# First transfers of a decoder layer in 128 KB pieces, and TensorE's first products ordered by piece

## What was changed

x comes in four pieces of 128 KB, each with its own semaphore, two on either queue; the first head of Q comes in two pieces. Copies and subtractions of these go piece by piece. `project_first` takes its 24 products in another order, with a wait for every piece. K of pair 0 comes as two transfers, one to a head, is split by head, and has a function of its own, `project_first_keys`, which takes all 12 products of one head before the other. The idle products are 56 instead of 72. The arithmetic is the same. Shown without the declarations of semaphores.

```diff
@@ -24,7 +24,7 @@
 LAST = PAIRS - 1
 Q, K, V, G, O = PARTS = range(5)
 PROJ = 4
-XT_CUTS = 2
+XT_CUTS = 4
 RAW_SLOTS = 7
 SPLIT_SLOTS = 6
 CHUNKS = 8
@@ -46,7 +46,7 @@
 WO_PLACE = {LAST - 1: (LAST - 1, V), LAST: (LAST, Q)}
 U_PLACE = {LAST - 1: (LAST - 1, G), LAST: (LAST, K)}
 AHEAD_OF_LOADS = (1, 2)
-WARM_UP = 72
+WARM_UP = 56
 
 HI_ON_DVE = {(0, K), (0, V), (0, G)}
 
@@ -301,8 +303,12 @@
                     else:
                         sp.wait_ge(w_split, PROJ * before + part_before + 1)
                 if n == 0:
-                    sp.dma_start(xt[:, 2:KT, :], x_t[:, 2:KT, :]).then_inc(x_rest_in, 16)
-                if n:
+                    for kt in (2, 3):
+                        sp.dma_start(xt[:, kt, :], x_t[:, kt, :]).then_inc(x_in[kt], 16)
+                elif n == 1:
+                    sp.dma_start(part(0, K)[:, 0, :], w_pairs[0, :, K, 0, :]).then_inc(key_head_in, 16)
+                    sp.dma_start(part(0, K)[:, 1, :], w_pairs[0, :, K, 1, :]).then_inc(raw_in[1], 16)
+                else:
                     sp.dma_start(part(p, j), w_pairs[p, :, j, :, :]).then_inc(raw_in[n % RAW_SLOTS], 16)
 
             def load_chunk(c):
@@ -310,7 +316,9 @@
                     sp.wait_ge(terned, 2 * (c - FC_SLOTS) + 2)
                 sp.dma_start(wf[:, c % FC_SLOTS, :], w_ffn[c, :, :]).then_inc(wf_in[c], 16)
 
-            sp.dma_start(part(0, Q)[:, 0, :], w_pairs[0, :, Q, 0, :]).then_inc(first_in, 16)
+            for half in range(2):
+                c = slice(half * SEQ, (half + 1) * SEQ)
+                sp.dma_start(part(0, Q)[:, 0, c], w_pairs[0, :, Q, 0, c]).then_inc(first_in[half], 16)
             for p in range(PAIRS):
                 for j in range(PROJ):
                     load_part(p, j)
@@ -355,21 +363,47 @@
                     return last
 
                 pe.wait_ge(first_hi_ok, 1)
-                pe.wait_ge(x_hi_ok, 1)
-                products(hi, x_hi, 0, (0, 1))
-                pe.wait_ge(x_split, 1)
-                products(hi, x_lo, 0, (0, 1))
-                pe.wait_ge(x_hi_rest, 1)
-                products(hi, x_hi, 0, (2, 3))
+                for kt in (0, 1):
+                    pe.wait_ge(x_hi_ok, kt + 1)
+                    products(hi, x_hi, 0, (kt,))
+                for kt in (0, 1):
+                    pe.wait_ge(x_split, kt + 1)
+                    products(hi, x_lo, 0, (kt,))
                 pe.wait_ge(first_lo_ok, 1)
-                products(lo, x_hi, 0, range(KT))
+                products(lo, x_hi, 0, (0, 1))
+                pe.wait_ge(first_hi_ok, 2)
+                for kt in (2, 3):
+                    pe.wait_ge(x_hi_rest, kt - 1)
+                    products(hi, x_hi, 0, (kt,))
+                pe.wait_ge(first_lo_ok, 2)
+                products(lo, x_hi, 0, (2, 3))
                 pe.wait_ge(w_hi_ok, 1)
                 products(hi, x_hi, 1, range(KT))
-                pe.wait_ge(x_split, 2)
-                products(hi, x_lo, 0, (2, 3))
-                products(hi, x_lo, 1, range(KT))
+                pe.wait_ge(x_split, 3)
+                products(hi, x_lo, 1, (0, 1))
+                products(hi, x_lo, 0, (2,))
+                pe.wait_ge(x_split, 4)
+                products(hi, x_lo, 0, (3,))
+                products(hi, x_lo, 1, (2, 3))
                 pe.wait_ge(w_split, 1)
                 products(lo, x_hi, 1, range(KT)).then_inc(projected, 1)
+
+            def project_first_keys():
+
+                bank = projection_bank(0, K)
+                hi, lo = parts(0, K)
+                steps = [(head, m, kt) for head in range(2) for m in range(3) for kt in range(KT)]
+                for i, (head, m, kt) in enumerate(steps):
+                    if kt == 0 and m == 0:
+                        pe.wait_ge(w_hi_dve if head else key_head_hi, 1)
+                    if kt == 0 and m == 2 and head == 0:
+                        pe.wait_ge(key_head_lo, 1)
+                    if kt == 0 and m == 2 and head == 1:
+                        pe.wait_ge(w_split, 2)
+                    w, x = [(hi, x_hi), (hi, x_lo), (lo, x_hi)][m]
+                    last = mm(bank[:, head * SEQ:(head + 1) * SEQ], w[:, head, kt * P:(kt + 1) * P], x[:, kt, :],
+                              start=i == 0, stop=i == len(steps) - 1)
+                last.then_inc(projected, 1)
 
             def project(p, j, halves=range(2)):
 
@@ -497,8 +531,10 @@
                     mix(0)
                 if p in GAMMA_IN:
                     gamma_bound(GAMMA_IN[p])
-                project(p, K)
+                if p:
+                    project(p, K)
                 if p == 0:
+                    project_first_keys()
                     project(0, V)
                     project(0, G)
                     scores(0)
@@ -803,13 +839,17 @@
                 act.wait_ge(thr_ok, 6 if k == 0 else 9)
                 fn(tern[:, c, s], wf[:, c % FC_SLOTS, s], ACT.Sign, scale=-1.0, bias=thr[:, k, 0:1]).then_inc(signed, 1)
 
-            act.dma_start(xt[:, 0:2, :], x_t[:, 0:2, :]).then_inc(x_in, 16)
+            for kt in (0, 1):
+                act.dma_start(xt[:, kt, :], x_t[:, kt, :]).then_inc(x_in[kt], 16)
             act.dma_start(part(0, Q)[:, 1, :], w_pairs[0, :, Q, 1, :]).then_inc(raw_in[0], 16)
 
-            act.wait_ge(first_in, 16)
-            fn(parts(0, Q)[0][:, 0, :], part(0, Q)[:, 0, :], ACT.Copy).then_inc(first_hi_ok, 1)
-            act.wait_ge(x_rest_in, 16)
-            fn(x_hi[:, 2:KT, :], xt[:, 2:KT, :], ACT.Copy).then_inc(x_hi_rest, 1)
+            for half in range(2):
+                c = slice(half * SEQ, (half + 1) * SEQ)
+                act.wait_ge(first_in[half], 16)
+                fn(parts(0, Q)[0][:, 0, c], part(0, Q)[:, 0, c], ACT.Copy).then_inc(first_hi_ok, 1)
+            for kt in (2, 3):
+                act.wait_ge(x_in[kt], 16)
+                fn(x_hi[:, kt, :], xt[:, kt, :], ACT.Copy).then_inc(x_hi_rest, 1)
             split_hi(0, Q)
 
             act.wait_ge(small_in, 16)
@@ -1081,21 +1121,35 @@
                     ALU.min).then_inc(terned, 1)
 
 
-            dve.wait_ge(x_in, 16)
-            v.tensor_copy(x_hi[:, 0:2, :], xt[:, 0:2, :]).then_inc(x_hi_ok, 1)
-            dve.wait_ge(x_hi_ok, 1)
-            tt(x_lo[:, 0:2, :], xt[:, 0:2, :], x_hi[:, 0:2, :].bitcast(F32), ALU.subtract).then_inc(x_split, 1)
+            def split_x(kt):
+                tt(x_lo[:, kt, :], xt[:, kt, :], x_hi[:, kt, :].bitcast(F32), ALU.subtract).then_inc(x_split, 1)
+
             first, first_hi, first_lo = part(0, Q), *parts(0, Q)
-            dve.wait_ge(first_hi_ok, 1)
-            tt(first_lo[:, 0, :], first[:, 0, :], first_hi[:, 0, :].bitcast(F32), ALU.subtract).then_inc(first_lo_ok, 1)
-            dve.wait_ge(x_hi_rest, 1)
-            tt(x_lo[:, 2:KT, :], xt[:, 2:KT, :], x_hi[:, 2:KT, :].bitcast(F32), ALU.subtract).then_inc(x_split, 1)
+            for kt in (0, 1):
+                dve.wait_ge(x_in[kt], 16)
+                v.tensor_copy(x_hi[:, kt, :], xt[:, kt, :]).then_inc(x_hi_ok, 1)
+                dve.wait_ge(x_hi_ok, kt + 1)
+                split_x(kt)
+            for half in range(2):
+                c = slice(half * SEQ, (half + 1) * SEQ)
+                dve.wait_ge(first_hi_ok, half + 1)
+                tt(first_lo[:, 0, c], first[:, 0, c], first_hi[:, 0, c].bitcast(F32),
+                   ALU.subtract).then_inc(first_lo_ok, 1)
+            for kt in (2, 3):
+                dve.wait_ge(x_hi_rest, kt - 1)
+                split_x(kt)
             dve.wait_ge(small_in, 16)
             ts(neg_slope[:, :], slope_in, -1.0, None, ALU.mult).then_inc(dve_const, 1)
             dve.wait_ge(w_hi_ok, 1)
             tt(first_lo[:, 1, :], first[:, 1, :], first_hi[:, 1, :].bitcast(F32), ALU.subtract).then_inc(w_split, 1)
-            for j in (K, V):
-                split_w(0, j)
+            keys, keys_hi, keys_lo = part(0, K), *parts(0, K)
+            for head, (hi_done, lo_done) in enumerate(((key_head_hi, key_head_lo), (w_hi_dve, w_split))):
+                dve.wait_ge(raw_in[1] if head else key_head_in, 16)
+                v.tensor_copy(keys_hi[:, head, :], keys[:, head, :]).then_inc(hi_done, 1)
+                dve.wait_ge(hi_done, 1)
+                tt(keys_lo[:, head, :], keys[:, head, :], keys_hi[:, head, :].bitcast(F32),
+                   ALU.subtract).then_inc(lo_done, 1)
+            split_w(0, V)
             ts(normw_half[:, :], normw, 0.5, None, ALU.mult).then_inc(dve_const, 1)
             ts(neg_u[:, :], fst, -1.0, -U_CAP, ALU.mult, ALU.max).then_inc(bias_ok, 1)
             dve.wait_ge(bias_ok, 1)
```

More of the change, by code:

```diff
@@ L180, in decoder_layer @@
         raw_in = [sem(f"raw_in{s}") for s in range(RAW_SLOTS)]
-        x_in, x_rest_in = sem("x_in"), sem("x_rest_in")
+        x_in = [sem(f"x_in{kt}") for kt in range(KT)]
         xr_in, ctx_in, small_in = sem("xr_in"), sem("ctx_in"), sem("small_in")
@@ L188, in decoder_layer @@
         w_hi_ok, w_hi_dve = sem("w_hi_ok"), sem("w_hi_dve")
```

(4 more changed lines are left out.)

## The computation

```python
# x: (8, 256, 512); 16 heads of 128, taken in 8 pairs
qkv  = silu(x @ Wqkv.T)            # q, k, v of every head
gate = sigmoid(x @ Wg.T)
qk   = (q @ k.T) * decay           # causal decay, blocks of 64 and a state
out  = rms_norm(qk @ v) * norm_w
x = layernorm(x + (gate * out) @ Wo.T)
x = layernorm(x + wkv(time_decay, time_first, k=x, v=ctx))
x = layernorm(x + bitlinear(gelu(bitlinear(x, w_fc)), w_proj))   # ternary weights
```

## Baseline

| | us |
|---|---|
| median of 3 runs | 198.49 (198.12 to 198.51) |
| the profiled execution's own time | 198.32 |
| its span on the slowest core | 196.6 |
| TensorE busy (share of the span) | 186.8 (95%) |
| VectorE busy | 143.6 (73%) |
| ScalarE busy | 128.4 (65%) |

### Its profile

One profiled execution on the slowest core, in us unless ns is written; L12 is line 12 of the kernel. 1 busy time (PEld: TensorE's weight loads), 2 busy tenths in 40 slices (PEclk: granted clock), 3 DMA queues, 4 the chain that ended last, 5 costly groups with the idle time before them and its releaser, 6 DMA issues.

```text
span 196.6 us, 3971 instructions; the slowest of 8 cores (195.2 to 196.6 us)
## 1 busy us (share of the span) xinstructions
PE 186.8 (95%) x1564; PEld 169.1 (86%) x1564; DVE 143.6 (73%) x249; ACT 128.4 (65%) x208; POOL 18.6 (9%) x32
## 2 busy tenths in 40 slices
PE   7699999999999999999999999999999999999980
PEld 7599999999899899999989999999888598568730
DVE  0495896934839997967725898677759598776893
ACT  2399827846999918985779984574342389465601
POOL 6000000020002002002000200200201300211021
PEclk9999999999999999999999999999999999999998
DMA  4999999999999864996997000000000000000002
GB/s 77 276 309 328 355 338 338 356 333 324 350 269 303 285 256 148 268 282 271 277 279 301 5 0 0 5 0 0 0 0 3 0 3 0 3 0 5 0 0 107
DMA packets 7969, 31.72 MB, mean 161 GB/s; under 512 B 896, under 2 KB 912, under 8 KB 6928
## 3 DMA queue, kind: packets, MB, share of 16 engines
q1 hardware_dynamic: 7632, 30.94, 47.9%
q10 hardware_dynamic: 288, 0.52, 1.4%
q0 software_dynamic: 32, 0.02, 0.1%
HBM read 30.95 MB, written 0.52 MB: 160 GB/s over the span
## 4 chain that ended last, share of the span: by engine, by line
PE 86%; DMA 4%; DVE 3%; issue 3%; ACT 2%; POOLq 0%; POOL 0%; SPq 0%; DVEq 0%; ACTq 0%
PE pj L400 43%; PE y L671 4%; PE y L459 4%; DMA xt<-x_t 4%; PE y L458 4%; PE y L460 4%; PE ot L431 3%; PE sc L409 3%; PE pj L643 2%; PE misc L643 2%; PE misc L526 2%; PE sc L410 2%; PE ot L432 2%; PE ot L400 1%; PE misc L400 1%
## 5 line engine op out<-in xcount | busy, mean ns | idle before, releaser
L400 PE MATMUL pj<-x_hi,w_hi 128*128 128x256 f32 x176 | 50.0, 290 | 0.0
L400 PE MATMUL pj<-x_hi,w_lo 128*128 128x256 f32 x176 | 48.6, 283 | 0.0
L400 PE MATMUL pj<-x_lo,w_hi 128*128 128x256 f32 x176 | 48.6, 283 | 0.0
L1033 DVE TENSOR_TENSOR w_lo<-raw,w_hi 128x1024 fp32r<-128x1024 f32 x31 | 38.1, 1254 | 8.8 <-ACT w_hi L788 8.7
L400 PEld LDWEIGHTS pj<-x_hi,w_hi 128*128 128x128 f32 x176 | 33.2, 191 | 0.0
L400 PEld LDWEIGHTS pj<-x_lo,w_hi 128*128 128x128 f32 x176 | 33.2, 191 | 0.0
L400 PEld LDWEIGHTS pj<-x_hi,w_lo 128*128 128x128 f32 x176 | 33.1, 191 | 0.0
L788 ACT ACTIVATE w_hi<-raw 128x1024 fp32r<-128x1024 f32 (+1 forms) x29 | 29.6, 1040 | 0.9 <-DMA raw<-w_pairs 0.9
L1080 DVE SCALAR_TENSOR_TENSOR tern<-wf,thr,tern 128x1024 f16<-128x1024 f32 x16 | 20.3, 1279 | 2.2 <-ACT tern L804 2.2
L1457 POOL TENSOR_TENSOR sq_sum<-sq_sum,sq 128x512 f32<-128x512 f32 x6 | 7.8, 1300 | 112.8 <-ACT sq L750 112.8
L804 ACT ACTIVATE tern<-wf,thr 128x1024 f16<-128x1024 f32 x16 | 17.9, 1143 | 0.0
(11 more groups left out here) (244 smaller groups left out, 394.5 us busy)
## 6 DMA issues: line engine op xcount, KB each, us to landing
raw<-w_pairs SPq DMA_DIRECT2D x39, 512.0 KB, 11.1
wf<-w_ffn SPq DMA_DIRECT2D x8, 1024.0 KB, 10.3
xr<-x_rows SPq DMA_DIRECT2D x1, 512.0 KB, 15.6
xt<-ctx_t SPq DMA_DIRECT2D x1, 512.0 KB, 16.6
out<-y_out SPq DMA_DIRECT2D x2, 256.0 KB, 2.1
raw<-w_pairs SPq DMA_DIRECT2D x1, 256.0 KB, 5.9
xt<-x_t ACTq DMA_DIRECT2D x1, 256.0 KB, 6.8
xt<-x_t SPq DMA_DIRECT2D x1, 256.0 KB, 7.5
```

The source lines that it names most:

```text
L400: last = mm(bank[:, half * SEQ:(half + 1) * SEQ], a, b, start=i == 0, stop=i == len(order) - 1)
L1033: tt(lo, part(p, j), hi.bitcast(F32), ALU.subtract).then_inc(w_split, 1)
```

## Forecast, written ahead of the run

TensorE's start was taken as bound by waits for data, chiefly the second head's high part. Both limits allowed 0.3 to 0.5 us gain, less 0.1 to 0.2 us for smaller pieces and issues: 198.1 us, range 197.4 to 198.8 us.

## Timing with the edit

Run time went up by 1.0%.

The changed kernel took 200.55 us (median, 200.01 to 200.92) beside 198.5 us for the kernel before on the same chip: a ratio of 1.0101, 95% interval 1.0083 to 1.0119. It is 1% slower.

The account below looks back on a forecast made before the run.

Parts of the forecast that it names:

- TensorE's start is bound by the last operands of the first group: Kernel start: TensorE waits for data; before the second head's high part exists only 10 of 24 first products can run.
- If landings stay: Second head's high part: with its transfer still landing at about 8.96 us, its copy ends near 9.75 us, not 9.92 us.
- The sum: From the second head's copy, 14 products of 0.12 us bring K to about 11.5 us instead of 11.83 us: 0.3 us.
- The allowance for smaller pieces and later issues: First transfers: smaller pieces and three more issues of 0.4 us ahead of later weights may cost 0.1 to 0.2 us.
- The 16 fewer idle products are worth nothing: TensorE's idle products before the first data: 16 fewer end sooner, at 5.5 us, but lie in a wait, so no gain.
- The first product did move: TensorE's first product: starts at 7.2 to 7.6 us instead of 8.27 us, which is not itself the gain.
- The bound behind it, the weights of pair 1: Pair 1's first weights: ready on VectorE at about 21.47 us, taken up by TensorE at 21.8 us; 0.3 us of slack.
- The way to a slower kernel: ScalarE queue's third transfer lands 0.8 us later: 14 products start at 10.7 us, K at 12.4 us, kernel takes 199.0 us.

## Looking back

### Why the prediction was wrong

The prediction was 198.1 us, a little faster; the kernel took 200.55 us, outside its range of 197.4 to 198.8 us. Its reading that TensorE's start is bound by the last operands of the first group held. Three of its terms failed: the landings, the clock and the idle products.

**The main cause: the smaller first transfers.** They bring the first operands early and the last ones late. With nothing of the change but its transfers the kernel took 1.0130 of the time of before (1.0107 to 1.0154). With the rest of the change kept and the 72 idle products back it took 1.0069 (1.0037 to 1.0101) with the small transfers and 1.0012 (0.9992 to 1.0031) with the transfers of before. The high copy of the second head of Q, which 14 of the first 24 products wait for, began at 8.23, 8.84 and 8.84 us in the mean of the cores in three profiled executions with the transfers of before, and at 9.24 to 10.11 us in four with the small ones. What in the small transfers costs the time is open in part. Shorter contiguous runs cost something by themselves: the kernel before with x read in runs of 1 KB instead of 2 KB, by the same two transfers, took 1.0073 (1.0047 to 1.0098). But there only the second head of Q came late, while with the small transfers alone the second half of x did too, copied at 9.57 us in the mean instead of 8.21 us. The two further issues ahead of the last piece of x were not measured apart.

**"If landings stay" was the step that failed first.** The prediction expected the second head's high copy to end near 9.75 us instead of 9.92 us. On the slowest profiled core it ended at 10.35 us: it began at 9.74 us instead of 9.30 us, 0.44 us later, and in the mean of the eight cores at 9.24 us instead of 8.23 us. About half of the 0.44 us is not the landing: ScalarE copies x pieces 2 and 3 ahead of that head, from 9.00 us instead of 8.76 us, and the two instructions take 0.84 us together where one took 0.63 us. The sum had left that second part out: with both pieces landing as before, the two copies alone would have made the head 0.2 us later and not earlier. The allowance for smaller pieces and later issues was 0.1 to 0.2 us; it should have been 0.4 us on that core and 1 us in the mean. The Trainium skill, in "DMA: Bandwidth & Descriptors", section "Measured (HBM→SBUF, 128 partitions, SWDGE, issued from GpSimd)", advises transfers of 1 MiB or more and calls those under 64 KB dominated by their descriptors, measured on one core with transfers issued from GpSimd. Here, with all cores loading and SyncE and ScalarE issuing, pieces of 128 KB already carried less than transfers of 256 KB: 1.60 MB instead of 1.73 MB between 1 and 9 us in the mean of the cores.

**The clock was not in the sum at all, and is the larger part on the slow cores.** TensorE did six products by 6.9 us, stood still for 2.67 us, and its granted clock was 0.50, the 1.2 GHz level, from about 11.4 to 14.8 us and 1.00 on either side: 23 products in 4 us where there had been 36. From the second head's copy to the products of V took 6.81 us there and 5.33 us on a core that kept its clock: that is 1.48 us of the 1.72 us by which V was late on the slowest core. In that profile the three cores with gaps of 2.01, 2.09 and 2.67 us lost the clock and ended at 198.1 to 198.3 us; the five with 1.73 us or less kept it and ended at 195.5 to 196.8 us. The Trainium skill, in "TensorE: Matmul & The Clock Gate", section "What's actually happening", says that the throttled clock is the default and activity releases it, with two levels only; the rows agree, 1.00 and 0.50. Since the slowest of eight cores is the time, one core that loses its clock is enough, and in each of the four executions of the changed kernel at least one did, 8 of the 32 cores or more. The clock is not the whole cost: with the small transfers and 72 idle products a core at full clock still ended at 198.3 us, its second head copied at 10.71 us.

**"The 16 fewer idle products are worth nothing" was wrong.** With 56 instead of 72 and nothing else changed the kernel took 1.0032 (1.0003 to 1.0062), barely clear of nothing. They lie in a wait, as the prediction said, but TensorE stands still the longer without them: before, the longest gap ahead of the first product was 1.52 us, with 56 it reached 3.00 us, part of it from data that came later in that execution, and that core lost its clock. With them put back the changed kernel took 1.0069 instead of 1.0101, and with 16 in the later gap 1.0067; the intervals overlap and the first was not timed side by side with the others, so the size in that setting is not settled.

**What held.** The first product did move, to 5.93 us, even earlier than the 7.2 to 7.6 us forecast, and this was no gain, as argued: 14 of the 24 products still wait for the second head. The new order did shorten the way from that head's copy to V by 0.20 us (5.33 instead of 5.53 us), where the sum had 0.3 us; with the old transfers most of that is gone (5.38 to 5.82 us), and no gain shows in the time. The order and the copies by piece also seem to give back part of what the pieces cost: 1.0130 with the small transfers alone, 1.0069 with the rest of the change but its count of idle products, though on two chips. The bound behind it, the weights of pair 1, was not reached: on the slowest core they were ready at 21.74 us and taken up at 23.54 us. The way to a slower kernel was named, a late second head, with 199.0 us; it lacked the clock.

That the fallen clock came only of the fewer idle products does not hold: with 72 of them again the changed kernel still took 1.0069, and gaps of 2.5 us remained. Not told apart: what K by heads does alone, and why the cores differ; which of them come late changes from one execution to the next.

### What to carry to other kernels

A first product that starts earlier is worth nothing unless the last operand of the same group comes earlier too; look at the landing of the last piece, on the slowest core, and when a transfer is halved look whether its contiguous runs become shorter. Count the copies that go with the pieces: two half copies took 0.84 us where one took 0.63 us, ahead of the operand that everything waited for. Where idle products bridge the wait for the first data, look at the gaps of all cores and of several executions, not only at the slowest core of one. A few real products ahead of a long wait did not keep the clock here: six, then 2.67 us of waiting, and it fell.

### What the runs showed of the hardware that was not expected

- Runs of 1 KB instead of 2 KB in two transfers of 256 KB at the start cost 0.73% of a 199 us kernel. Between 8 and 12 us each core moved 276 to 299 GB/s in that kernel and 292 to 348 GB/s in the other seven. Up to 8 us the cores of all eight kernels had 115 to 209 GB/s, 141 GB/s on core 5 before.
- The cores of one execution get their first data at very different times: in the kernel before, the first half of x was copied between 4.66 and 7.70 us.
- Over the 64 cores of the eight profiled executions, the granted clock fell on all 11 cores that stood for over 2 us ahead of K, on 5 of the 27 whose longest gap was 0.86 to 1.82 us, and on none of the 26 with less. The gap alone does not decide it: of the 27, one fell behind 0.89 us and another kept its clock behind 1.73 us. On core 5 of the changed kernel it fell about 2 us after work had resumed, on its cores 0 and 3 within 0.2 us of the end of the gap, and in the kernel before with 56 idle products once 0.5 us ahead of the end, so a fallen clock has to be looked for in the gap and behind it.
- By 9 us the SyncE queue of core 0 had carried 0.87 MB in the changed kernel, more than the 0.52 MB of Q's first head and x ahead of K in that queue, and yet the last x piece was copied only at 9.71 us, after a wait for its transfer. By these numbers data issued later moved ahead of it or its landing was seen late; no view tells which.
